# Two wide pieces in place of four for the maximum over the FFN's gated rows

## The chip, the cores and the metric
One core of a Trainium2 chip. TensorE (PE) does matmuls and transposes, VectorE (DVE) reductions and elementwise work, ScalarE (ACT) activations and evacuations, GpSimd (POOL) elementwise work in SBUF, and SyncE (SP) issues the DMAs. The metric is the device time of one execution in microseconds, as a median over runs. Time before: 803.3 us, median of 3 runs (802.32 to 803.55).

## The reference
```python
def ffn(x, W1, W2):                      # W1 2048x512, W2 512x2048
    h = silu(bitlinear(x, W1))
    return bitlinear(h, W2)
def bitlinear(x, w):                     # 8-bit activations, ternary weights
    return einsum('bsd,fd->bsf', act_quant(x), weight_quant(w))
def act_quant(x):
    scale = 127.0 / clip(max(abs(x), axis=-1), 1e-05)
    return clip(round(x * scale), -128, 127) / scale
x = x + xattn(layernorm(x), ctx, ctx)    # 8 heads, softmax over 512 columns
x = x + ffn(layernorm(x), W1, W2)        # x is 16 x 256 x 512
```
The change touches the `max(abs(h))` of each token over its 2048 hidden columns, inside the second `act_quant`.

## The kernel before
The 4096 tokens are cut into 32 tiles of 128 rows by 512 columns. Each tile is a slot of 16 steps ("units"), and a pass over one tile is spread over several slots: the layer norm and splitting of queries and keys come some 40 steps before the softmax, the FFN 20 to 46 steps after it starts. `PLAN` gives the step of every piece of work, relative to the tile's own slot. `due` finds what falls on a step, modulo 16, and `ORDER` gives, for each engine, the order of pieces that fall on the same step. So each engine runs a fixed list, the same in every slot, which mixes work for several tiles. Between engines semaphores count finished pieces; an engine waits in its list where an operand or a buffer is not ready.

The attention part needs the row maxima of the scores. PE computes the scores twice: once transposed, for the exponentials (`scores`, L873, 16 per tile, `st`, two banks) and once upright for the maxima (`maxima`, L883, 16 per tile, `mxp`, two banks). DVE reads each maxima bank with a reduction (`maximum`, L708, `mx`). The two banks alternate, so matmul m waits until the reads of numbers 0 to m-2 are done: `wait(pe, max_done, slot, UNITS, off, m - 1)`.

The FFN part of a tile: `first` (L953) makes the 2048 hidden columns in four chunks of 512, alternately in bank_b and bank_a; ACT takes the tanh (L621), DVE the gate (`gate`, L777, into `hu`, a row of 2048 f32 columns in `late`). Then DVE takes the largest absolute value of each chunk (`hidden_max`, L782, into `hmx`), and of the four results (`hidden_scale`, L789), and makes the factors with small operations (L796 to L809). With the factor, POOL (`hidden_quantise`, L536) and ACT (L602) quantise two chunks each; PE transposes (L912), ACT evacuates (L596), PE does the second matmul (`second`, L924), ACT rescales (L630), POOL adds the residual (L542).

Modulo 16 the steps of DVE that matter lie so: step 14 has gate 1, hidden_max 0, and the reads of maxima 5 and 6; step 15 has hidden_max 1 and the read of maximum 7; step 0 gate 2; step 1 gate 3; step 2 hidden_max 2; step 3 hidden_max 3, the read of maximum 8, the hidden scale and the transpose of the softmax denominators. PE has maxima 5 at step 14, 6 at step 15, 7 at step 0 and 8 at step 1, each behind the scores matmul of its step.

Other pieces that the prediction speaks of: the denominators are transposed, inverted and spread by DVE (L719, L723, L727); `attend` (L733) multiplies them into the values product `pv` (L893); POOL adds the residual (L512), DVE and POOL do the second layer norm (L738 to L751, L517, L523), POOL sums pairs of probability tiles for the denominators (L502), and DVE splits the scaled keys into high and low halves (`kl`, L702, two SBUF operands in, one out). PE's `key_norm` (L930) puts a column in bank_a.

Of the kernel before, what the change touches and what calls it, by code (L numbers as in the profile page):

```python
# [6 lines left out]
B, S, D = 16, 256, 512  # L7
# [3 lines left out]
P = 128  # L11
# [4 lines left out]
FC = F // D  # L16
FG = F // P
RING = 4
# [51 lines left out]
    first=[28, 28, 31, 32],  # L70
    tanh=[28, 28, 31, 32],
    gate=[29, 30, 32, 33],
    hidden_max=[30, 31, 34, 35],
    hidden_scale=[35],
    hidden_quantise=[26, 26],
    ht=[37, 39],
# [83 lines left out]
def wait(engine, sem, slot, per_tile, off, more):  # L160

    value = slot.at(per_tile, off, more)
    if value > 0:
        engine.wait_ge(sem, value)


def build(nc, x, ctx_in, values_t, w1t_in, w2t_in, out):
    f32 = mybir.dt.float32
    f16 = mybir.dt.float16
    ALU = mybir.AluOpType  # L170
    ACT = mybir.ActivationFunctionType
    AX = mybir.AxisListType
# [8 lines left out]
    with stack:  # L181
        def sb(name, shape, dt):
            return stack.enter_context(nc.sbuf_tensor(name, shape, dt))
# [4 lines left out]
        def sem(name):  # L188
            return stack.enter_context(nc.semaphore(name))
# [28 lines left out]
        hu = late[:, RING * D:RING * D + F]  # L218
# [14 lines left out]
        bn2 = sb("bn2", [P, RING, 6], f32)  # L233
        mv2 = sb("mv2", [P, RING, 2], f32)
        sm2 = sb("sm2", [P, RING, 8], f32)
        hmx = sb("hmx", [P, RING, FC], f32)
        sm3 = sb("sm3", [P, RING, 8], f32)
        wst = sb("wst", [P, 2, 12], f32)
        half = sb("half", [P, 1], f32)
# [55 lines left out]
        hidden_parts = sem("hidden_parts")  # L295
# [25 lines left out]
        gate_done = sem("gate_done")  # L321
# [346 lines left out]
        def _(dve):  # L668
# [108 lines left out]
                dve.scalar_tensor_tensor(out=hu[:, w], in0=th[:, fc % 2, :], scalar=1.0, in1=bank[:, :],  # L777
                                         op0=ALU.add, op1=ALU.mult).then_inc(gate_done, 1)

            def hidden_max(slot, off, fc):  # L780
                wait(dve, gate_done, slot, FC, off, fc + 1)
                dve.tensor_reduce(out=hmx[:, slot.ring(off), fc:fc + 1], in_=hu[:, fc * D:(fc + 1) * D], axis=AX.X, op=ALU.max,  # L782
                                  apply_absolute_value=True).then_inc(hidden_parts, 1)

            def hidden_scale(slot, off):
                r = slot.ring(off)
                sm = sm3[:, r, :]
                wait(dve, hidden_parts, slot, 4, off, 4)
                dve.tensor_reduce(out=sm[:, HMAX:HMAX + 1], in_=hmx[:, r, :], axis=AX.X, op=ALU.max).then_inc(hidden_peak, 1)  # L789

            def hidden_scale_b(slot, off):
# [48 lines left out]
            def run(slot):  # L840
                steps = {"max_read": maximum, "ct_low": maximum_low,
                         "hidden_scale": hidden_scale, "hidden_scale_b": hidden_scale_b,
                         "hidden_scale_c": hidden_scale_c, "hidden_scale_d": hidden_scale_d, "norm2b": norm2b,
                         "moments2": moments2, "absmax2": absmax2, "scale2": scale2, "scale2_b": scale2_b,
                         "gate": gate, "invert": invert, "invert_b": invert_b, "invert_c": invert_c,
                         "attend": attend, "norm2": norm2, "hidden_max": hidden_max, "key_scale": key_scale,
                         "key_scale_b": key_scale_b, "kl": key_low, "stats_x": stats_x, "aggregate": aggregate,
                         "moments": moments}
                for u in range(UNITS):
                    for name in ORDER["dve"]:  # L850
                        for off, number in due(u, name):
                            if slot.has(off):
                                steps[name](slot, off, *number)
                    for at, step, *which in weights:
                        if at == UNITS * slot.b + u:
                            step(*which)
# [141 lines left out]
```

## Time and profile before
| what | us |
|---|---|
| median of 3 runs | 803.3 |
| the profiled execution | 802.65 |
| its span in the trace | 800.9 |
| PE busy | 724.1 (90%) |
| DVE busy | 721.5 (90%) |
| ACT busy | 634.3 (79%) |
| POOL busy | 606.1 (76%) |
| hidden_max (L782), 128 instructions | 83.4 |
| maximum (L708), 512 instructions | 335.1 |

TensorE's granted clock is 0.99 of full speed over the span. Both PE and DVE are busy for nine tenths of the span, so the averages do not say which of them sets the time; the chain of waits and the timelines do. The busy time of an instruction counts from its start to its end, and neighbours on an engine overlap a little, so start-to-start distances say how long an instruction holds its engine.

### The profile page before, as it was taken

How to read it: one execution, taken by the hardware profiler on the slowest of the kernel's cores; microseconds unless marked ns; L12 is line 12 of the kernel's file. 1: busy time of each engine (PE TensorE's matmuls, PEld its weight loads, DVE VectorE, ACT ScalarE, POOL GpSimd, SP SyncE). 2: the span in 40 equal slices, each digit the busy share in tenths (PEclk: the TensorE clock that was granted, in tenths of full speed). 3: DMA queues.
4: the chain of work that ended last, by engine and by line, in shares of the span. 5: the costliest groups of instructions: out<-in, count | busy, mean ns of one | idle time of the engine just before them, and what ended most of it. 6: DMA issues, size and time to landing. Idle time of an engine off the chain costs nothing.

```text
span 800.9 us, 13866 instructions
## 1 busy us (share of the span) xinstructions
PE 724.1 (90%) x4324; PEld 276.8 (35%) x4324; DVE 721.5 (90%) x1596; ACT 634.3 (79%) x1017; POOL 606.1 (76%) x619
## 2 busy tenths in 40 slices
PE   0349999999999999999999999999999999999984
PEld 0012233333333333333333333333333333333332
DVE  1898899999999999999999999999999999998552
ACT  4567688888888888888888888888888888877853
POOL 2215778888898888888889888888888988887861
PEclk9999899999999999999999999999999999999998
DMA  8553223233233333323323333333332333331100
GB/s 294 191 133 98 91 75 101 75 85 103 88 83 106 106 107 106 100 74 87 103 88 82 107 107 106 106 92 80 88 103 88 83 106 106 81 80 41 41 19 21
DMA packets 53960, 76.66 MB, mean 96 GB/s; under 512 B 7808, under 2 KB 32384, under 8 KB 52864
## 3 DMA queue, kind: packets, MB, share of 16 engines
q1 hardware_dynamic: 53888, 75.79, 33.3%
q8 instruction: 35, 0.57, 0.3%
q14 instruction: 37, 0.30, 0.1%
HBM read 41.94 MB, written 8.39 MB: 63 GB/s over the span
## 4 chain that ended last, share of the span: by engine, by line
PE 75%; DVE 8%; ACT 8%; issue 3%; DMA 3%; POOL 1%; SPq 1%; POOLq 0%; ACTq 0%; DVEq 0%
PE pv L893 15%; PE bank_b L924 13%; PE st L873 12%; PE mxp L883 11%; PE bank_b L953 7%; PE bank_a L953 7%; PE dn L902 7%; DVE mx L708 4%; ACT probs L569 4%; ACT late L596 3%; DMA late<-w 2%; PE bank_a L912 2%; PE bank_a L930 1%; DVE late L827 1%; DVE late L829 1%
## 5 line engine op out<-in xcount | busy, mean ns | idle before, releaser
L569 ACT ACTIVATE probs<-st,sm 128x512 f32<-128x512 f32 x512 | 333.7, 685 | 51.3 <-PE st L873 51.1
L502 POOL TENSOR_TENSOR sums<-probs 128x512 f32<-128x512 f32 x256 | 322.3, 1275 | 44.6 <-ACT probs L569 44.5
L708 DVE TENSOR_REDUCE mx<-mxp 128x1 f32<-128x512 f32 x512 | 335.1, 679 | 11.4 <-PE mxp L883 9.2
L883 PE MATMUL mxp<-ks,qs 96*128 96x512 f16 x512 | 195.5, 402 | 32.7 <-DVE mx L708 25.7
L873 PE MATMUL st<-qs,ks 98*128 98x512 f16 x512 | 195.0, 393 | 1.4 <-ACT probs L569 1.4
L924 PE MATMUL bank_b<-w2t,late 128*128 128x512 f16 x512 | 132.6, 382 | 3.0 <-ACT late L596 3.0
L893 PE MATMUL pv<-probs,vt 128*32 128x512 f32 x1024 | 130.6, 605 | 0.0
L883 PEld LDWEIGHTS mxp<-ks,qs 96*128 96x128 f16 x512 | 52.9, 104 | 117.3 <-DVE mx L708 87.1
L536 POOL TENSOR_SCALAR late<-late,sm 128x512 f32<-128x512 f32 x64 | 43.7, 696 | 60.4 <-DVE sm L808 60.4
L873 PEld LDWEIGHTS st<-qs,ks 98*128 98x128 f16 x512 | 47.8, 99 | 115.4 <-issue 55.3
L782 DVE TENSOR_REDUCE hmx<-late 128x1 f32<-128x512 f32 x128 | 83.4, 673 | 0.0
L596 ACT ACTIVATE late<-bank_a 128x1024 f16<-128x1024 f16 x64 | 65.6, 1025 | 13.7 <-PE bank_a L912 13.7
L924 PEld LDWEIGHTS bank_b<-w2t,late 128*128 128x128 f16 x512 | 49.4, 97 | 57.0 <-ACT late L596 4.9
L953 PE MATMUL bank_b<-w1t,xqt 128*128 128x512 f16 x256 | 66.3, 381 | 2.5 <-ACT xqt L612 1.8
L953 PE MATMUL bank_a<-w1t,xqt 128*128 128x512 f16 x256 | 65.7, 379 | 0.0
L902 PE MATMUL dn<-sums,ones 128*32 128x512 f32 x512 | 60.8, 592 | 0.0
L777 DVE SCALAR_TENSOR_TENSOR late<-late,bank_b 128x512 f32<-128x512 f32 x64 | 43.1, 674 | 14.9 <-ACT late L621 14.9
L590 ACT CAST qh<-xn 128x512 f16<-128x512 f32 x32 | 19.8, 618 | 41.7 <-POOL xn L485 41.7
L621 ACT ACTIVATE late<-bank_b,sm 128x512 f32<-128x512 f32 x64 | 44.0, 687 | 10.0 <-PE bank_b L953 8.3
L621 ACT ACTIVATE late<-bank_a,sm 128x512 f32<-128x512 f32 x64 | 44.0, 688 | 10.0 <-PE bank_a L953 7.2
L602 ACT ACTIVATE late<-late,sm 128x512 f32<-128x512 f32 x64 | 46.3, 723 | 6.2 <-DVE sm L808 6.2
L512 POOL TENSOR_TENSOR late<-att,xr 128x512 f32<-128x512 f32 x32 | 40.6, 1268 | 10.5 <-DVE att L733 10.5
(77 smaller groups left out, 913.4 us busy)
## 6 DMA issues: line engine op xcount, KB each, us to landing
cs<-ctx SPq DMA_DIRECT2D x32, 256.0 KB, 3.0
xs<-x SPq DMA_DIRECT2D x32, 256.0 KB, 3.6
late<-w SPq DMA_DIRECT2D x8, 1024.0 KB, 6.9
ks<-kh SPq DMA_DIRECT2D x64, 128.0 KB, 3.3
qs<-qh SPq DMA_DIRECT2D x64, 128.0 KB, 3.6
xr<-x SPq DMA_DIRECT2D x32, 256.0 KB, 4.1
vt<-values_t SPq DMA_DIRECT2D x32, 256.0 KB, 3.9
out<-late SPq DMA_DIRECT2D x32, 256.0 KB, 2.0
```

The costliest lines, as they stand in the source:

```text
L502: pool.tensor_tensor(sums[:, pair, h, :], probs[:, 2 * pair, h, :], probs[:, 2 * pair + 1, h, :], ALU.add).then_inc(sum_done, 1)
L569: act.activation(probs[:, c, h, :], st[u % 2][:, :], ACT.Exp, scale=sm1[:, r, ESC:ESC + 1]).then_inc(exp_done, 1)
L596: act.activation(hqt[:, FG // 2 * g:FG // 2 * (g + 1), :], bank_a[:, :].bitcast(f16).rearrange("p (c t) -> p c t", t=P), ACT.Copy, bias=-O ...
L621: act.activation(th[:, fc % 2, :], bank[:, :], ACT.Tanh, scale=sm2[:, slot.ring(off), HZ:HZ + 1]).then_inc(tanh_done, 1)
L708: dve.reduce_max(mx[:, slot.ring(off), NC * h + c:NC * h + c + 1], mxp[m % 2][:, :], axis=AX.X).then_inc(max_done, 1)
L782: dve.tensor_reduce(out=hmx[:, slot.ring(off), fc:fc + 1], in_=hu[:, fc * D:(fc + 1) * D], axis=AX.X, op=ALU.max, apply_absolute_value=Tru ...
L873: pe.matmul(st[u % 2][:, :], ks[0:3 * DH + 2, r, h, c * P:(c + 1) * P], qs[0:3 * DH + 2, r, h, :], start=True, stop=True).then_inc(st_done, 1)
L883: pe.matmul(mxp[m % 2][:, :], qs[0:3 * DH, r, h, c * P:(c + 1) * P], ks[0:3 * DH, r, h, :], start=True, stop=True).then_inc(mx_done, 1)
L893: last = pe.matmul(pv[DH * h:DH * (h + 1), :], vt[:, k, c, DH * h:DH * (h + 1)], probs[:, c, h, :], start=(c == 0), stop=(c == NC - 1), sk ...
L902: last = pe.matmul(dn[DH * h:DH * (h + 1), :], ones[:, 0:DH], sums[:, pair, h, :], start=(pair == 0), stop=(pair == 1), skip_group_check=True)
L924: last = pe.matmul(bank_b[:, :], hqt[:, f, :], w2t[:, f, :], start=(f == 0), stop=(f == FG - 1))
L953: last = pe.matmul(bank[:, :], xqt[:, j, :], w1t[:, j, fc * D:(fc + 1) * D], start=(j == 0), stop=(j == NC - 1))
```

## The change
`hidden_max` runs twice per tile in place of four times, each time over 1024 columns of `hu`. The first is planned on step 31, where the piece over chunk 1 was, and waits for gates 0 and 1; the second is on step 35, where the piece over chunk 3 was, and waits for all four gates. `hmx` has two columns per tile, and `hidden_scale` waits for two parts and reduces over two columns. Nothing else differs.

```diff
-    hidden_max=[30, 31, 34, 35],
+    hidden_max=[31, 35],
-        hmx = sb("hmx", [P, RING, FC], f32)
+        hmx = sb("hmx", [P, RING, 2], f32)
-            def hidden_max(slot, off, fc):
-                wait(dve, gate_done, slot, FC, off, fc + 1)
-                dve.tensor_reduce(out=hmx[:, slot.ring(off), fc:fc + 1], in_=hu[:, fc * D:(fc + 1) * D], axis=AX.X, op=ALU.max,
+            def hidden_max(slot, off, n):
+                wait(dve, gate_done, slot, FC, off, 2 * n + 2)
+                dve.tensor_reduce(out=hmx[:, slot.ring(off), n:n + 1], in_=hu[:, 2 * n * D:2 * (n + 1) * D], axis=AX.X, op=ALU.max,
                                   apply_absolute_value=True).then_inc(hidden_parts, 1)
             def hidden_scale(slot, off):
-                wait(dve, hidden_parts, slot, 4, off, 4)
+                wait(dve, hidden_parts, slot, 2, off, 2)
```

## Rows read from the trace of the kernel before

**Rows 1.** The page's shares of the chain that ended last, by engine.
```profile
PE 75%; DVE 8%; ACT 8%; issue 3%; DMA 3%; POOL 1%; SPq 1%; POOLq 0%; ACTq 0%; DVEq 0%
```
**Rows 2.** Chain of waits in mid-run: start us, us, what.
```profile
414.02 0.33 PE mxp L883
...
415.43 0.22 PE mxp L883
...
420.75 0.34 PE st L873
...
423.52 0.35 PE bank_a L930 x2
```
**Rows 3.** Timeline of the weight loads, three tiles: start us, us, what [idle before].
```profile
124.72 0.10 PEld L883 LDWEIGHTS mxp<-ks,qs 96*128 96x128 f16 x1 [0.43 <-DVE mx L708]
...
413.95 0.10 PEld L883 LDWEIGHTS mxp<-ks,qs 96*128 96x128 f16 x1 [0.43 <-DVE mx L708]
...
703.21 0.10 PEld L883 LDWEIGHTS mxp<-ks,qs 96*128 96x128 f16 x1 [0.44 <-DVE mx L708]
```
**Rows 4.** Timeline of PE's matmuls, in two stretches of one period.
```profile
413.64 0.38 PE L873 MATMUL st<-qs,ks 98*128 98x512 f16 x1
413.96 0.39 PE L883 MATMUL mxp<-ks,qs 96*128 96x512 f16 x1
...
421.57 0.61 PE L912 MATMUL bank_a<-idh,late 128*128 128x128 f16 x8
```
**Rows 5.** Timeline of DVE in the same period, gates and reductions.
```profile
412.63 0.67 DVE L782 TENSOR_REDUCE hmx<-late 128x1 f32<-128x512 f32 x1
413.23 1.27 DVE L708 TENSOR_REDUCE mx<-mxp 128x1 f32<-128x512 f32 x2
...
416.21 0.68 DVE L777 SCALAR_TENSOR_TENSOR late<-late,bank_a 128x512 f32<-128x512 f32 x1
416.81 1.27 DVE L782 TENSOR_REDUCE hmx<-late 128x1 f32<-128x512 f32 x2
418.00 0.68 DVE L708 TENSOR_REDUCE mx<-mxp 128x1 f32<-128x512 f32 x1
```
**Rows 6.** Groups by line on DVE: busy us, mean ns | idle before us.
```profile
L782 DVE TENSOR_REDUCE hmx<-late 128x1 f32<-128x512 f32 x128 | 83.4, 673 | 0.0
...
L827 DVE TENSOR_SCALAR late<-late,wst 128x2048 f32<-128x2048 f32 x8 | 10.2, 1278 | 0.0
...
L789 DVE TENSOR_REDUCE sm<-hmx 128x1 f32<-128x4 f32 x32 | 4.6, 143 | 0.1
```
**Rows 7.** Timeline of DVE in the drain, two dependent pairs.
```profile
770.57 0.70 DVE L727 STREAM_TRANSPOSE rden<-rspread 128x512 f32<-128x512 f32 x1
771.37 0.69 DVE L733 TENSOR_TENSOR att<-pv,rden 128x512 f32<-128x512 f32 x1
...
785.02 1.27 DVE L782 TENSOR_REDUCE hmx<-late 128x1 f32<-128x512 f32 x2
786.33 0.16 DVE L789 TENSOR_REDUCE sm<-hmx 128x1 f32<-128x4 f32 x1
```
**Rows 8.** Timelines of DVE and POOL: the loop through kl and attend.
```profile
75.58 0.73 DVE L702 SCALAR_TENSOR_TENSOR kl<-cs,sm,kh 128x512 f16<-128x512 f32 x1
...
407.04 2.49 POOL L502 TENSOR_TENSOR sums<-probs 128x512 f32<-128x512 f32 x2
...
408.50 1.58 DVE L702 SCALAR_TENSOR_TENSOR kl<-cs,sm,kh 128x512 f16<-128x512 f32 x1
...
419.98 0.70 DVE L727 STREAM_TRANSPOSE rden<-rspread 128x512 f32<-128x512 f32 x1
...
420.03 1.37 POOL L536 TENSOR_SCALAR late<-late,sm 128x512 f32<-128x512 f32 x2 [1.65 <-DVE sm L808]
...
420.82 0.69 DVE L733 TENSOR_TENSOR att<-pv,rden 128x512 f32<-128x512 f32 x1
421.43 1.92 DVE L708 TENSOR_REDUCE mx<-mxp 128x1 f32<-128x512 f32 x3
```

## The prediction
> **What bounds the kernel now.** I read the chain of waits first. TensorE (PE) holds 75% of it, VectorE (DVE) and ScalarE 8% each [rows 1]. So a microsecond taken from DVE is worth something only where PE waits for DVE. In mid-run the chain is nearly all PE. It leaves PE where the last scores matmul (at 420.75 us) leads through ScalarE to the matmul into bank_a at 423.52, 2.8 us later [rows 2]. One more delay hides in a PE piece: the maxima matmul at 414.02 takes 0.33 us in the chain, the next one 0.22 [rows 2].
>
> The weight-load timeline explains it: ahead of this matmul the weight load sat idle for 0.43 us and was released by DVE's maximum (L708) [rows 3]. The same row is there 26 tiles of work apart, at 124.72 and at 703.21. Their distance over 26 is the period, 22.25 us, and there are 27 such stalls. In the instruction timeline the scores matmul starts at 413.64 and the maxima matmul behind it at 413.96, a step of 0.32 us [rows 4], against the 0.22 that such a matmul takes of the chain elsewhere [rows 2]. PE loses 0.10 us per tile here.
>
> Which DVE instruction it waits for follows from the code and DVE's timeline. `maxima` number 7 waits until the reads of numbers 0 to 5 are done (`max_done`). DVE's order in this stretch is: gate 1, hmax 0, read of m5, read of m6, hmax 1, read of m7, gate 2, gate 3, hmax 2, hmax 3, read of m8. The read of m5 starts at 413.23, the pair ends at 414.50, so the first ends at about 413.90, and PE starts at 413.96 [rows 5]. Ahead of that read stands hmax 0, at 412.63.
>
> **The change part by part.** 1. *The first two partial maxima.* Step 30 disappears and one reduction over 1024 columns stands at step 31, where hmax 1 stood. Now m5 and m6 are read directly after gate 1, 0.60 us sooner (413.23 less 412.63) [rows 5]. The read of m5 would end at 413.30, well before PE wants matmul 7, at 413.86. The stall of 0.10 us goes. The operand of m5's read, matmul 5, is older than the scores matmul of 413.64 by a whole FFN chunk, so DVE has it.
>
> 2. *Price of a wide reduction.* None is in the trace. Reductions over 512 columns last 673 ns and over 4 columns 143 ns [rows 6]: (673-143)/508 = 1.04 ns a column, so 1024 columns last about 1.21 us, an estimate. Back to back starts are 0.595 us apart (416.81 to 418.00 for two) [rows 5], 0.08 less than the duration, so the wide one holds DVE for 1.13 us where two held it for 1.19. It saves 0.06 each. Bounds: below, it could run at the rate of DVE's 2048-column pass at 1278 ns [rows 6], half of that being 0.64 us; above, two whole durations, 1.35 us, holding 1.27. I take 1.13, as the two reduction rows are the same operation and type, the 2048-column pass is another.
>
> 3. *A wait that is new.* hmax 2 now starts right behind gate 3 without needing it, at 416.81, 0.60 us after gate 3 started [rows 5]. The wide reduction needs gate 3's last column. A dependent DVE instruction starts 0.04 us after its producer's end (hmax to hidden scale, 785.02+1.27 to 786.33) and at worst 0.09 (770.57+0.70 to 771.37) [rows 7]. So it starts at 416.21+0.67+0.04 = 416.92, not 416.81: +0.11. Less 0.06 from part 2 this pair costs +0.05; with the first pair's -0.06 DVE per tile is even, -0.01. Behind the waiting instruction stand the read of m8, the hidden scale, and the denominators' chain that ends in the attend product; what these feed is weighed below.
>
> VectorE: DVE Perf Modes (The DRAIN you can't avoid) in the Trainium skill has a rule for this: the next DVE operation does not start until the pipe is empty, and a semaphore after each one costs nothing extra. The trace differs, as starts at 0.60 us for durations of 0.67 show, against 0.71 for a dependent one. By the rule the new wait would be free and DVE would gain some 0.1 us a tile, which PE, not DVE, would still cap.
>
> 4. *The hidden scale.* It reads 2 columns for 4: two columns at 1.04 ns are nothing. The hidden scale decides when POOL can quantise, and POOL waits 1.65 us for it in this tile [rows 8]. That looks tempting and is worth nothing: POOL's first half starts at 420.03 and lasts under 0.7 of its pair's 1.37, while the transposes that need it start at 421.57, where PE arrives by itself [rows 4, 8]. Some 0.8 us of cover; DVE would have to be that much later to be felt.
>
> 5. *What is late next.* With PE 0.10 us sooner everything it feeds moves. DVE and POOL form a loop of their own: attend product, residual, second norm, POOL's pair sums, then DVE's `kl` (L702), the gates, the reductions, the next attend product. `kl` lasts 1.58 us at 408.50 beside POOL's two sums (407.04 to 409.53) and 0.73 us at 75.58 where no sum was running at its start: it waits for a sum to end, so slack ahead of it is lost [rows 8]. GPSIMD Engine Reference (Specifications) in the Trainium skill names this contention, for DVE instructions with two SBUF inputs, and `kl` is one; the trace agrees, 1.58 against 0.73. Without that rule the idle time ahead of `kl` would also be slack, and the rival below would weigh less.
>
> The loop's real slack: the attend product could start 0.09 after the reciprocals' transpose ends (419.98+0.70) but starts at 420.82, 0.05 later, since PE's values end at 420.75 [rows 2, 8]. Three reads of maxima behind it last 1.92 us where 2 x 0.595 + 0.68 = 1.87, another 0.05 spent on PE's matmul [rows 8]. With the 0.01 of part 3 the loop can go 0.11 us faster, PE wants 0.10. It just fits.
>
> **Sum.** 27 stalls x 0.10 = 2.7 us gained. In the drain, the chain passes twice through gate 3 and both reductions of a tile (ahead of 769.16 and of 786.33, the latter in rows 7), and each time the new wait costs 0.05: 0.1 lost. Net 2.6. The profiled execution took 802.65 us around its span of 800.9, giving 800.05; the median of the three runs is 803.3, and I forecast from that, 800.7.
>
> **Rivals.** *No measurable change: the loop or another wait takes it.* The fit is by 0.01 us. If the new wait costs 0.09 in place of 0.04, DVE is 0.04 a tile slower, the loop gives 0.06, and 27 x 0.06 - 0.1 = 1.5 us: 801.8. If a further wait (ScalarE's leg to 423.52, POOL's xn) eats everything, 803.4. For it: several loops are within 0.1 us of each other. Against: every row on ScalarE's leg starts from a PE piece.
>
> *Slower: the wide reduction costs more than two narrow ones.* At the upper bound, holding DVE for 1.27 us, DVE gets 2 x 0.08 + 0.11 = 0.27 us a tile more. The loop's 0.10 slack covers part; 0.17 x 27 = 4.6 us stays and the drain adds 0.3: 808. It decides from 1.185 us of holding on, a duration of about 1.26. Against it: the two reduction rows lie on a line with the engine's rate, and DVE passes of 2048 columns show no penalty for width.
>
> *More than forecast through `kl`.* If PE's lead lets `kl` be ready before the first sum ends at about 408.29, it is through 1.2 us sooner and the second sum pays instead. DVE then has room, but PE still sets the period: as forecast, 800.7, or 0.3 less if attend products come sooner at the run's ends.
>
> **How the numbers follow.** Forecast with its own spread (800.2 to 801.6) 0.50; `kl` let through early 0.05; the gain lost, wholly or to under 1.6 us (801.7 to 804.0), 0.35; slower 0.10. About 0.2%, 1.6 us, is what a measurement can tell from no change. So faster 0.55, within 0.2% 0.35, slower 0.10. The likeliest time is 800.7. The range goes from 799.9 (the whole 2.7 and spread of the runs, which was 1.2 us before) to 804.2, leaving most of the slower case out.
>
> **What would show it.** The maxima matmul behind the first scores matmul of a tile starts 0.22 us after it, with no release by DVE; the period falls from 22.25 to 22.15 us. The reduction lasts 1.21 us, x64. hmax's second piece starts 0.04 after gate 3's end. The attend product keeps being started by PE, or by the loop if that binds: then its gap behind the transpose is 0.09 us. What would make me wrong: a period of 22.25 with a new PE idle elsewhere (first place to look: the matmul into bank_a, and the maxima matmuls after the attend product), or a reduction lasting 1.26 us or more.

## The result and the profile after

| | kernel before | changed kernel |
|---|---|---|
| median of 15 runs each, us | 803.91 | 801.76 |
| ratio, 95% interval | | 0.9975 [0.9966, 0.9984] |
| span of the profiled execution, us | 800.9 | 799.6 |
| distance of attend products in mid-run (L733), median, us | 22.25 | 22.17 |
| hmax (L782), busy us | 83.4 | 77.6 |

The ratio makes 2.0 us less, with an interval of 1.3 to 2.7. The forecast was 2.6. Its rival with a part of the gain lost, 1.5, lies in the interval as well, so the time does not choose between them; the period, below, does.

The page of the changed kernel: shares of the chain that ended last, and the two reduction groups (busy us, mean ns | idle before).

```profile
DVE 57%; PE 35%; issue 3%; DMA 2%; ACT 1%; POOL 1%; SPq 1%; POOLq 0%; DVEq 0%; ACTq 0%
...
L708 DVE TENSOR_REDUCE mx<-mxp 128x1 f32<-128x512 f32 x512 | 333.9, 678 | 10.7 <-PE mxp L883 8.5
...
L782 DVE TENSOR_REDUCE hmx<-late 128x1 f32<-128x1024 f32 x64 | 77.6, 1213 | 1.2
```

The chain has changed sides. It was 75% PE [rows 1]; it is now 57% DVE and 35% PE. The wide reduction lasts 1.213 us in the mean, as estimated, and half as many are there. The idle time of 1.2 us before it, over 64, is new, where the narrow ones had none [rows 6].

The timeline of the changed kernel, PE's matmuls and weight loads at the place of the stall:

```profile
413.72 0.38 PE L873 MATMUL st<-qs,ks 98*128 98x512 f16 x1
413.94 0.38 PE L883 MATMUL mxp<-ks,qs 96*128 96x512 f16 x1
...
413.51 0.10 PEld L873 LDWEIGHTS st<-qs,ks 98*128 98x128 f16 x1
413.72 0.10 PEld L883 LDWEIGHTS mxp<-ks,qs 96*128 96x128 f16 x1
```

The maxima matmul follows the scores matmul by 0.22 us, where it was 0.32 [rows 4], and no release by DVE stands behind its weight load [rows 3]. That stall is gone.

DVE in the same period of the changed kernel:

```profile
408.57 1.65 DVE L702 SCALAR_TENSOR_TENSOR kl<-cs,sm,kh 128x512 f16<-128x512 f32 x1
...
412.78 1.27 DVE L708 TENSOR_REDUCE mx<-mxp 128x1 f32<-128x512 f32 x2
413.98 1.20 DVE L782 TENSOR_REDUCE hmx<-late 128x1 f32<-128x1024 f32 x1
415.11 0.67 DVE L708 TENSOR_REDUCE mx<-mxp 128x1 f32<-128x512 f32 x1
...
416.30 0.67 DVE L777 SCALAR_TENSOR_TENSOR late<-late,bank_a 128x512 f32<-128x512 f32 x1
417.00 1.22 DVE L782 TENSOR_REDUCE hmx<-late 128x1 f32<-128x1024 f32 x1
418.14 0.68 DVE L708 TENSOR_REDUCE mx<-mxp 128x1 f32<-128x512 f32 x1
...
420.13 0.70 DVE L727 STREAM_TRANSPOSE rden<-rspread 128x512 f32<-128x512 f32 x1
420.93 0.69 DVE L733 TENSOR_TENSOR att<-pv,rden 128x512 f32<-128x512 f32 x1
421.54 1.88 DVE L708 TENSOR_REDUCE mx<-mxp 128x1 f32<-128x512 f32 x3
```

Three readings. The reads of maxima 5 and 6 now stand directly behind gate 1. The first wide piece holds DVE for 1.13 us (413.98 to 415.11), against 1.19 for two narrow ones. The second starts 0.70 us behind gate 3 and holds DVE for 1.14, so gate and pair together take 1.84 where they took 1.79 [rows 5]. And the attend product starts 0.10 us behind the transpose's end (420.83), where it was 0.14 [rows 8]: it no longer waits for PE.

The chain of waits of the changed kernel agrees. It passes from `kl` through DVE alone to the attend product, on to two reads of maxima and only then into PE:

```profile
407.96 0.69 DVE mx L708
408.66 1.57 DVE kl L702
...
420.21 0.63 DVE rden L727
...
420.93 0.69 DVE att L733
421.62 1.21 DVE mx L708 x2
422.83 0.05 issue
422.88 0.39 PE mxp L883
```

From there the chain stays on PE up to the read ahead of the next `kl`, as it books all of `kl` as DVE's own work. What holds `kl` stands in the rows of POOL and DVE:

```profile
425.54 0.55 POOL L517 TENSOR_TENSOR sm<-sm,half 128x1 f32<-128x1 f32 x1 [0.22 <-DVE sm L751]
...
429.35 2.49 POOL L502 TENSOR_TENSOR sums<-probs 128x512 f32<-128x512 f32 x2
...
430.73 1.66 DVE L702 SCALAR_TENSOR_TENSOR kl<-cs,sm,kh 128x512 f16<-128x512 f32 x1
```

POOL starts its part of the second norm when DVE's moments are there, waits for no other engine up to the end of its two sums at 431.84, and `kl` ends 0.55 us behind that. This is how DVE and POOL make one loop.

PE pays at another place, the matmuls into bank_a that the prediction named as the first place to look:

```profile
423.92 1.03 PE L924 MATMUL bank_b<-w2t,late 128*128 128x512 f16 x4
424.52 0.15 DVE L690 TENSOR_SCALAR sm<-bank_a 128x1 f32<-128x1 f32 x1
424.79 0.46 PEld L912 LDWEIGHTS bank_a<-idh,late 128*128 128x128 f16 x8 [0.33 <-issue]
424.82 0.61 PE L912 MATMUL bank_a<-idh,late 128*128 128x128 f16 x8
```

The transposes may overwrite bank_a only when DVE has read `key_norm`'s column from it (L690). Their weight load starts 0.27 us behind that read here and in the kernel before (424.45 to 424.72). But they now start 0.90 us behind the second matmuls, where it was 0.86 (423.95 to 424.81) and is 0.86 to 0.87 in the kernels below that reach 22.13. These 0.04 us are the difference between 22.17 and 22.13.

### The profile page after: what moved, and what is told of

The parts are those of the page before. It is cut to its first block, busy times and chain, and to the rows that moved or that the text cites. A ratio compares the mean times of both kernels' runs of the same rounds, so it can differ in the third digit from the quotient of the medians.

```text
span 799.6 us, 13802 instructions
## 1 busy us (share of the span) xinstructions
PE 723.7 (91%) x4324; PEld 277.2 (35%) x4324; DVE 721.0 (90%) x1532; ACT 633.9 (79%) x1017; POOL 605.2 (76%) x619
## 4 chain that ended last, share of the span: by engine, by line
DVE 57%; PE 35%; issue 3%; DMA 2%; ACT 1%; POOL 1%; SPq 1%; POOLq 0%; DVEq 0%; ACTq 0%
DVE mx L708 20%; PE bank_b L924 13%; DVE late L777 8%; DVE hmx L782 8%; PE mxp L883 8%; PE st L873 6%; DVE kl L702 5%; DVE att L733 3%; DVE rden L727 2%; DVE dspread L719 2%; PE pv L893 2%; DMA late<-w 2%; PE bank_a L912 2%; PE bank_b L953 1%; DVE late L827 1%
## 5 line engine op out<-in xcount | busy, mean ns | idle before, releaser
L883 PE MATMUL mxp<-ks,qs 96*128 96x512 f16 x512 | 195.5, 402 | 34.3 <-DVE mx L708 30.2
L883 PEld LDWEIGHTS mxp<-ks,qs 96*128 96x128 f16 x512 | 53.1, 104 | 112.5 <-DVE mx L708 82.2
L782 DVE TENSOR_REDUCE hmx<-late 128x1 f32<-128x1024 f32 x64 | 77.6, 1213 | 1.2
L596 ACT ACTIVATE late<-bank_a 128x1024 f16<-128x1024 f16 x64 | 65.5, 1024 | 14.7 <-PE bank_a L912 14.6
L702 DVE SCALAR_TENSOR_TENSOR kl<-cs,sm,kh 128x512 f16<-128x512 f32 x32 | 48.4, 1513 | 0.7 <-ACT kh L583 0.7
```

The costliest lines, as they stand in the source:

```text
L702: dve.scalar_tensor_tensor(out=kl[:, k, :], in0=cs[:, r, :], scalar=sm1[:, r, INVK:INVK + 1], in1=kh[:, k, :], op0=ALU.mult, op1=ALU.subtr ...
L782: dve.tensor_reduce(out=hmx[:, slot.ring(off), n:n + 1], in_=hu[:, 2 * n * D:2 * (n + 1) * D], axis=AX.X, op=ALU.max, apply_absolute_value ...
L883: pe.matmul(mxp[m % 2][:, :], qs[0:3 * DH, r, h, c * P:(c + 1) * P], ks[0:3 * DH, r, h, :], start=True, stop=True).then_inc(mx_done, 1)
```

## The experiments

In the table, saved us is what the ratio to runs of the kernel before on the same chip makes of 804, with the ends of its 95% interval. e1 to e9 are short names. The period is the median distance of attend products in mid-run.

| kernel | period, us | saved, us |
|---|---|---|
| before | 22.25 | |
| changed kernel, repeated | 22.18 | 1.8 (1.0 to 2.5) |
| e1: four narrow pieces, first one moved | 22.17 | 2.6 (1.6 to 3.6) |
| e3: first pair wide alone | 22.13 | 3.0 (2.1 to 3.9) |
| e4: second pair wide alone | 22.25 | -0.3 (-1.1 to 0.4) |
| e2: changed, first wide piece at step 30 | 22.90 | -17.5 (-18.7 to -16.4) |
| e5: changed, `kl` one step later | 22.13 | 3.0 (1.8 to 4.0) |
| e6: before, `kl` one step later | 22.13 | 3.0 (2.0 to 3.9) |
| e7: e5 and maxima 4 later | 22.27 | -0.6 (-1.4 to 0.2) |
| e8: e7 and first FFN chunks later | 23.61 | -42 |
| e9: e5 and first FFN chunks later | 23.39 | -34 |

**Is it the width or the place?** Two theories: A, the gain comes from where the first reduction stands relative to the reads of maxima 5 and 6; B, from the fixed cost of the instructions saved. The first kernel keeps all four narrow reductions and moves one.

```diff
-    hidden_max=[30, 31, 34, 35],
+    hidden_max=[31, 31, 34, 35],
```

> The kernel before with its four narrow maxima; only the first is planned one step later (31, 31, 34, 35), behind the reads of maxima 5 and 6. Theory A (position): the stall of 0.10 us ahead of maxima matmul 7 goes, PE could do 22.145 us a tile, and the loop of DVE and POOL has 0.08 us of slack, so the period falls from 22.245 to about 22.165 and the time by 2.2 us, as in the changed kernel. Theory B (fewer fixed costs on DVE): nothing is saved, the period stays 22.245 and the time is that of before.

Measured: 801.07 us, ratio 0.9968 [0.9955, 0.9980], period 22.17. The same gain with not an instruction saved. B, which allows none, is outside the interval (1.6 to 3.6 us) and falls. Its timeline has the same order of DVE's work, with narrow pieces:

```profile
412.41 1.27 DVE L708 TENSOR_REDUCE mx<-mxp 128x1 f32<-128x512 f32 x2
413.61 1.26 DVE L782 TENSOR_REDUCE hmx<-late 128x1 f32<-128x512 f32 x2
414.80 0.67 DVE L708 TENSOR_REDUCE mx<-mxp 128x1 f32<-128x512 f32 x1
```

**The two pairs one by one.** In both kernels `hidden_max` takes its bounds from a table of three pieces; `hmx` has three columns and `hidden_scale` waits for three parts. The lines are shown for the first, with the second's values behind the #:

```diff
-            def hidden_max(slot, off, fc):
-                wait(dve, gate_done, slot, FC, off, fc + 1)
+            def hidden_max(slot, off, n):
+                lo, hi = ((0, 2), (2, 3), (3, 4))[n]     # first pair wide, steps 31, 34, 35
+                wait(dve, gate_done, slot, FC, off, hi)  # second pair wide: (0,1), (1,2), (2,4), steps 30, 31, 35
```

> Three pieces: one wide over chunks 0 and 1 at step 31, two narrow at steps 34 and 35 as before. Theory A: the stall goes, DVE gains 0.06 us and has no new wait; the DVE loop would do 22.105, so PE's 22.145 sets the period: 2.7 us less than before, 0.4 to 0.5 less than the changed kernel. Theory B (fixed costs saved, half of the change's saving): about half of the change's gain, 1.1 us less than before.

> Three pieces: two narrow at steps 30 and 31 as before, one wide over chunks 2 and 3 at step 35, with the new wait for gate 3. Theory A: the stall ahead of maxima matmul 7 stays, DVE is 0.05 us a tile longer behind it, which the slack ahead of the attend product covers: period 22.24 to 22.26, time within 0.4 us of before. Theory B (fixed costs): half of the gain, 1.1 us less than before.

The first pair alone gives 800.77 us, ratio 0.9963 [0.9952, 0.9974], and the shortest period, 22.13. The second pair alone gives 804.25 us, 1.0004 [0.9995, 1.0014], with the period of before. Theory B wanted 1.1 us less from each, which lies outside both intervals. In the latter the stall is as it was (its file is a line longer, so L884 is the L883 of the others):

```profile
414.26 0.10 PEld L884 LDWEIGHTS mxp<-ks,qs 96*128 96x128 f16 x1 [0.44 <-DVE mx L708]
```

So the two pairs are seen apart. The whole gain is in the first pair. Its place is worth 0.08 us a tile (22.25 to 22.17, e1), and its width, 0.06 us less of DVE, another 0.04 on top (22.17 to 22.13, e3). The second pair, which looks like the same saving, gives these 0.04 back (22.13 against 22.17), since it must wait for gate 3. While PE's stall is still there the 0.05 us are covered, as e4 shows. Its chain is DVE for 53%, at the period of before: a few hundredths turn the shares of the chain over, and they are no measure of a gain.

The changed kernel beside them on the same chip:

> The changed kernel beside the three others on one chip: 2.0 to 2.3 us less than before, period 22.16 us.

801.92 us, ratio 0.9978 [0.9969, 0.9987], period 22.18, again.

**The same instructions at the wrong place.**

```diff
-    hidden_max=[31, 35],
+    hidden_max=[30, 35],
```

> The changed kernel with its first wide piece at step 30 in place of 31, so that it stands ahead of the reads of maxima 5 and 6 and right behind gate 1, which it must wait for. Same instructions, same count. Theory A (position): the read of m5 ends 0.53 (longer reduction) + 0.11 (new wait) later than in the kernel before, PE stalls 0.75 us a tile ahead of maxima matmul 7, and as the whole loop runs through it the period is about 22.9 us: 27 x 0.65 = 17 us more than before. Theory B (fixed costs): as the changed kernel, 2 us less than before.

821.13 us, ratio 1.0218 [1.0204, 1.0232], 17.5 us slower. The forecast of the period, 22.9, is met at 22.90. PE's weight load and the DVE rows:

```profile
422.94 0.10 PEld L883 LDWEIGHTS mxp<-ks,qs 96*128 96x128 f16 x1 [1.08 <-DVE mx L708]
...
420.37 0.67 DVE L777 SCALAR_TENSOR_TENSOR late<-late,bank_a 128x512 f32<-128x512 f32 x1
421.07 1.22 DVE L782 TENSOR_REDUCE hmx<-late 128x1 f32<-128x1024 f32 x1
422.21 1.88 DVE L708 TENSOR_REDUCE mx<-mxp 128x1 f32<-128x512 f32 x3
```

The idle time ahead of the load grew from 0.43 [rows 3] to 1.08, 0.65 more, and so did the period: 22.25 to 22.90. What DVE does here between maxima matmul 5 and its read costs the loop one for one; the number of instructions is that of the changed kernel.

**What sets 22.17 now?** By the prediction a loop of DVE and POOL through `kl`. If so, freeing `kl` from POOL's sums must let PE's own period through, and must do so in the kernel before as well, without a touch on the maxima.

The edit, on the changed kernel (e5) and on the kernel before (e6):

```diff
-    kl=[-37],
+    kl=[-36],
```

> The changed kernel with kl (L702) one step later (-36 for -37), behind the reads of maxima 3 and 4, where POOL has just ended its two sums and is idle. Theory A (the loop of DVE and POOL through kl sets 22.16 now): kl lasts about 0.75 to 0.9 us in place of 1.6, DVE has 0.7 us of room, and PE's own 22.145 sets the period, 0.4 us less in all than the changed kernel; the attend product is started by PE again. Rival (DVE's total work sets it, not its lock to POOL): period 22.16, kl as long as before.

> The kernel before, its four narrow maxima where they were, with kl one step later. Theory A: DVE reaches the read of m5 0.7 us sooner, so the stall of 0.10 us goes though no maximum was touched: period 22.145, 2.7 us less than before. Rival (the stall has to do with the partial maxima themselves): time of before.

On the changed kernel: 800.51 us, 0.9963 [0.9950, 0.9977]. On the kernel before: 800.83 us, 0.9963 [0.9951, 0.9975]. Both have the period 22.13, and the chain of both is PE for 74%. The rows of POOL and DVE in the latter, the kernel before with `kl` moved:

```profile
406.92 2.49 POOL L502 TENSOR_TENSOR sums<-probs 128x512 f32<-128x512 f32 x2
409.89 1.69 POOL L502 TENSOR_TENSOR sums<-probs 128x512 f32<-128x512 f32 x1 [0.48 <-ACT probs L569]
...
409.70 0.74 DVE L702 SCALAR_TENSOR_TENSOR kl<-cs,sm,kh 128x512 f16<-128x512 f32 x1
...
412.60 1.28 DVE L708 TENSOR_REDUCE mx<-mxp 128x1 f32<-128x512 f32 x2
...
420.60 0.69 DVE L733 TENSOR_TENSOR att<-pv,rden 128x512 f32<-128x512 f32 x1 [0.37 <-PE pv L893]
```

`kl` starts while POOL is idle, lasts 0.74 us in place of 1.58 [rows 8], and the sum that starts under it lasts 1.69 in place of some 1.27. The attend product waits for PE's values again. And the stall ahead of maxima matmul 7 is gone although hmax 0 still stands where it stood: the read of m5 simply comes sooner. So the stall was DVE's lateness at that read, and the reordering of the maxima is one cure among several. The rival, that DVE's work fills the period, does not fit: `kl` got shorter, and the changed kernel's DVE has an idle gap of 0.16 us ahead of its read at 406.34. That e3, e5 and e6 share one floor, 22.13, with PE for 71% and more of the chain in each, speaks for its being PE's; the forecast was 22.145.

**Can PE's next wait be had?** Between maxima matmuls 3 and 4 PE waits about 0.5 us for a read. The edit on top of e5, with `kl` still moved:

```diff
-    maxima=[-22, -22, -21, -20, -20, ...
-    max_read=[-22, -21, -21, -20, -20, ...
+    maxima=[-22, -22, -21, -20, -19, ...
+    max_read=[-22, -21, -21, -20, -19, ...
```

> e5 with maxima matmul 4 and its read one step later (-19 for -20), so that PE no longer waits for the read of m2 between matmuls 3 and 4 (0.5 us a tile in the chain: a matmul that would start 0.22 us behind the other starts 0.73 behind). Theory A: with DVE freed by e5's edit, PE gains these 0.5 us a tile: period 21.6 to 21.75, 12 to 16 us less than before. Rival: DVE's work alone fills 22.1 us a tile, and nothing more than e5 is gained.

804.41 us, 1.0008 [0.9998, 1.0017], period 22.27. Both the theory and the rival miss. The wait was covering another one:

```profile
409.69 0.38 PE L883 MATMUL mxp<-ks,qs 96*128 96x512 f16 x1
410.32 1.04 PE L953 MATMUL bank_b<-w1t,xqt 128*128 128x512 f16 x4 [0.25 <-ACT xqt L612]
...
409.67 0.60 ACT L612 ACTIVATE xqt<-bank_a 128x512 f16<-128x512 f16 x1
```

The first FFN matmul needs the tokens that ACT evacuates until 410.27. From maxima 3 to that matmul PE spends 0.63 us here, and spent 0.73 in the changed kernel with maxima 4 in between (408.21 to 408.94). So 0.10 is won, and maxima 4 costs its 0.22 at its new place (412.28): +0.12 on 22.13, where 0.14 was measured.

The next attempt put other work in front of that wait, by moving the first two FFN chunks, their tanh and gate 0 a step later, on e7 (e8) and on e5 (e9):

```diff
-    first=[28, 28, 31, 32],
-    tanh=[28, 28, 31, 32],
-    gate=[29, 30, 32, 33],
+    first=[29, 29, 31, 32],
+    tanh=[29, 29, 31, 32],
+    gate=[30, 30, 32, 33],
```

> e7 (kl and maxima matmul 4 one step later) with the first two chunks of the FFN's first matmul and their tanh one step later as well (29, 29) and gate 0 at 30. In e7 PE's time ahead of matmul 4 was taken by a new wait, of the first FFN chunk for ScalarE's token evacuation (L612 ends at 410.25, PE had been ready since about 409.9). Now the scores, maxima 4 and values of the next step stand ahead of that wait, 1.5 us of work. Theory A: the stall at matmul 4 and the wait for L612 both go, period 21.65 to 21.85, 11 to 16 us less than before. Rival: the second chunk pair now waits for gate 0 (both in bank_b), which comes one step later; 0.3 us or more a tile given back, period 22.0 or more.

> The same shift of the first two FFN chunks on e5, with maxima matmul 4 left where it was. Theory A (the wait at matmul 4, 0.5 us, has no other work in front of it on PE): that wait stays and PE's period stays about 22.13, time as e5, 2.7 us less than before. Rival (the shift of the chunks alone moves DVE's reads forward): a shorter period.

846.1 and 838.26 us: 42 and 34 slower, at periods of 23.61 and 23.39. The theories are wrong. The rival of e8 said 22.0 or more, but for 0.3 us at the second pair of chunks, and not for this; that of e9 forecast a gain. DVE's row and pieces of the chain of waits in e9:

```profile
406.23 0.69 DVE L777 SCALAR_TENSOR_TENSOR late<-late,bank_b 128x512 f32<-128x512 f32 x1 [1.84 <-ACT late L621]
...
400.85 1.22 POOL sums L502
...
402.31 0.69 ACT probs L569
...
404.43 0.97 PE bank_b L953 x4
...
407.02 0.69 DVE late L777
...
420.40 0.56 POOL sm L517
```

Gate 0 waits 1.84 us for its tanh. From there to the attend product and on to the second norm's moments, DVE has hardly a gap left, so this idle time cannot be made up. The loop of DVE and POOL now goes from POOL's sums through ACT and PE to the first FFN chunks and back to the gates. I had counted PE's waits and left out that gate 0 is where DVE's longest unbroken stretch starts. This account is read from the chain; no run tests it. How PE's 0.5 us could be won without that stays open.

No version beat the best simple one: the first pair wide alone (e3), or `kl` moved (e5, e6), each about 3.0 us under the kernel before. Against the changed kernel that is 1 us, within the intervals; only the periods, 22.13 against 22.17, tell them apart.

## Why the prediction was right, and where it was not

1. *The stall and its cure* (part 1): as forecast. The step at matmul 7 fell from 0.32 to 0.22 us. The kernel that only moves a narrow reduction (e1) isolates it, the one with the wide piece at step 30 (e2) reverses it at the price worked out (0.65 a tile). The stall was a little dearer than the 0.10 that I read: without it PE comes to 22.13, so it cost 0.11 to 0.12.

2. *Price of a wide reduction* (part 2): 1.21 forecast, 1.213 measured; held for 1.13 and 1.14, forecast 1.13. The rate of the 2048-column pass was the wrong neighbour, the two reduction rows the right ones. The rival "slower", which needed 1.26, is out.

3. *The new wait* (part 3): +0.11 forecast for the start, measured 0.70 against 0.60 behind gate 3, +0.10. Gate and pair: +0.05 forecast and measured. That the second pair brings nothing is shown by the kernel with it alone (e4). The trace shows that the wait costs 0.10 us. The rule that a semaphore between two DVE operations costs nothing extra (VectorE: DVE Perf Modes, The DRAIN you can't avoid, in the Trainium skill) doesn't hold for these two. The same section says that a next operation that is not held starts earlier, and the starts 0.60 us apart for durations of 0.67 agree with that.

4. *The hidden scale* (part 4): worth nothing, as forecast, but no run took it apart. DVE's factor now starts 1.6 us ahead of the transposes (419.96 to 421.55), where it was 1.8, and no PE wait appeared there.

5. *What is late next* (part 5) is the step that was mis-sized: the slack of the loop of DVE and POOL. I took it as 0.11 in all, and so let PE set the new period. The attend product's own gap is 0.10 in this stretch, not 0.09, and the three reads last 1.88 us when nothing holds them, not 1.87: 0.04 + 0.04 of slack. The 0.01 of part 3 would make it 0.09, but such a hundredth is not told apart here: e1, without it, has the period 22.17, and the changed kernel has 22.17 and 22.18. The period fell by 0.08, where PE alone would have given 0.12, and PE got its new wait of 0.04 behind L690. So it was the rival's mechanism, the loop takes a part of the gain, that came about, by a smaller slack and not by the dearer wait that the rival named; its 0.06 was too little and the forecast's 0.10 too much.

6. *The sum*: 27 stalls x 0.08 = 2.2, less 0.1 in the drain, gives 2.1 against the measured 2.0. With the loop's slack taken at 0.08 the working would have met the result. The forecast time also started from a median of three runs, 803.3, where fifteen give 803.91. From the first common attend product to the last (109.34 to 752.43 before, 110.53 to 751.43 after) the traces differ by 2.2 us. The spans differ by 1.3 only, because the first of these products came 1.2 us later in this execution; it lay between 109.67 and 112.62 in e1 and e3 to e7 and at 110.25 in the repeat of the changed kernel. I take that as scatter of the start; with one profile of most kernels it is not shown.

7. *`kl` let through early* did not come about by itself: it lasts 1.65 us after the change, 0.07 longer than before, since it now starts 0.07 us earlier against the sum's end. It takes a step in the plan to free it.

## What to carry to other kernels

Where two engines are both 90% busy, look for the one instruction at which one waits for the other and ask what stands ahead of the release on the other's list. Moving that out of the way gave the whole gain of this change, 0.08 us a tile; merging instructions saved DVE 0.06 us where nothing new had to be waited for and cost 0.05 where it made a wait for the instruction just ahead. Then add up the slack of the next loop from gaps measured at the same place, as a few hundredths of a microsecond per tile decide who sets the period.

## What the runs showed of the hardware

`kl`, a DVE instruction with two SBUF operands, and POOL's sums, which read SBUF, hold each other up, and the one that started first wins: `kl` lasts 0.74 us ahead of a sum, which is then 1.69 long in place of 1.27, and 1.58 to 1.65 us behind the start of one. It ends 0.55 us after the sum's end in both kernels (410.08 against 409.53, and 410.22 against 409.67). SBUF — State Buffer (SBUF: two separate sides) in the Trainium skill says the same: an exclusive lock, held for the whole instruction by the one that starts first. The trace agrees, 0.74 against 1.58 us for `kl`. For the schedule it means that 0.8 us of DVE's time per tile hang on which of the two starts first.

Independent reductions on DVE start 0.07 to 0.08 us before the previous one has ended, and the wide one that waits for the gate directly ahead starts 0.03 us after its end (416.97 to 417.00). This difference of 0.1 us is larger than what merging two instructions saves, 0.06.
